# Four-layer attention kernel: shift rows of both self-attention layers by transposes and ACT copies, two table loads and the drains at other places, fewer filler matmuls

## Chip, cores, metric

One core of one Trainium2 chip. The metric is the device time of one execution in microseconds (us). The kernel before: median 621.46 us of 3 runs (621.2 to 622.25).

## What is computed

Four blocks in a row on a small batch: a decoder layer (self-attention, cross-attention, gated feed-forward), a cross-attention followed by a state recurrence over 256 positions, a layer of self- and cross-attention with a feed-forward, and a last cross-attention. Every attention is the same formula with its own heads, key count, bias and mask:

```python
scores = einsum('bhqd,bhkd->bhqk', q, k) * scale   # + ALiBi bias in the first self-attention
attn = softmax(scores, axis=-1)                    # the third attention layer: times triu after the softmax
out = einsum('bhqk,bhkd->bhqd', attn, v)

def step(s, u_t):                                  # the recurrence, 64 states, 2 batches, 256 steps
    s = silu(s @ A.T) + u_t
    return (s, s)
```

Batch 2, 256 queries, width 128; keys are the 256 queries' own positions in the self-attentions and 512 context positions in the cross-attentions.

## The kernel before

The work is cut into 12 **units**, one for each attention layer and batch: layers SA0, CA0, CA1, SA2, CA2, CA3 (SA is self-attention with 256 keys, CA cross-attention with 512) give units 0 and 1, 2 and 3, up to 10 and 11. A unit is cut into **groups** of four heads: group (u, g). For a group TensorE (PE) does, in this order:

- `scores` (L842, in SA0 with a bias matmul L845): q times k into one of three PSUM banks, the `ring`; VectorE (DVE) takes a row maximum from each (L1278). Four items in SA layers, eight in CA layers.
- `shift`: the negated row maxima, split into two bf16 parts (L1286, L1288), are turned and put into two rows of `q_pack`, so that the next matmul subtracts them. Two ways exist, and `direct(gi)` chooses. By DMA: 2 transposes of 8 rows (L859), an ACT copy of 8x256 into `shift_t` (L1127), a DMA from SyncE's (SP) queue into `q_pack` (L790). Direct: 8 transposes of 2 rows (L855), an ACT copy of 2x1024 straight into `q_pack` (L1122), no DMA. Before, 9 of the 44 groups are direct: the first group of eight units, and group (6, 1).
- `step`: transposed scores of 128 keys (L878, in SA0 with L881) into one of two PSUM tiles; ScalarE (ACT) takes the exponential (L1111). In SA2 GpSimd (POOL) masks a copy (`triangle`, L1530).
- `values` (L915; in SA2 L904, L907, L911): probabilities times v, summed in `o_ps`.
- `drain` (ACT copy L1117), `finish` (PE transposes L967, DVE division L1297, L1300).

After its last group a unit goes through a **chain**: output projection (`attnT` L825, `oproj` L983) or, in SA2 and CA2, a round trip through DRAM (`zstore` L797, `zload` L803, `zadd` L1318); then `stats`, `pow`, `norm`, `nT` (PE L825, ACT L1136), in CA0 the gated feed-forward (`glu` L1028, `ffout` L1045), `tokd` (L1366, L1368), and `qproj` (L1007), `qsplit`, `qload` (six DMAs, L738) for unit u+2. Besides these stand the key and value projections of later units: `kproj` (L1007), `vproj` (bias matmuls L819, then L1018), and small items `mod1`, `mod2`, `flag` (L1078 to L1091), `cT` (L995).

The order on all engines is one list, `SCHED`, made by a greedy planner, `schedule()`. It takes from `parts(item)` how long an item holds each engine (a direct shift: PE 0.5, ACT 0.95; by DMA: PE 0.2, ACT 0.35, SP 0.5, DMA 2.0) and from `needs()` what must come first. Every engine runs its part of `SCHED` in order. So a new cost or a new need in one place moves items of any kind elsewhere.

`dense` (L930) and `keep_clock` (L923) are matmuls on constants whose result nobody reads: TensorE does them where it would stand idle. In the units of `BETWEEN` (4, 5, 8, 10) one follows each `scores` item of the first group and three follow its `shift`. The recurrence is the item `scan`: 255 rounds of a PE matmul (L942) and an ACT Silu (L1224) on a sum of 2 columns.

Of the kernel before, what the change touches and what calls it, by code (L numbers as in the profile page):

```python
# [31 lines left out]
ACT = mybir.ActivationFunctionType  # L32
# [93 lines left out]

def direct(gi):

    return GROUPS[gi][0] in AFTER_GAP and GROUPS[gi][1] == 0 or GROUPS[gi] == (6, 1)


BY_DMA = [gi for gi in range(len(GROUPS)) if not direct(gi)]
# [85 lines left out]
def needs():  # L218
# [3 lines left out]
    def line(items, *first):  # L222
        before = list(first)
        for item in items:
            n.setdefault(item, []).extend(before)
            before = [item]
# [86 lines left out]
    for f in range(4):  # L313
        line([("glu", 3, f)], ("ffout", 2))
    line([("relu", 9)], ("ffout", 8))
    line([("win", 4)], ("ffout", 3))
    line([("win", 5)], ("uproj", 4))

# [113 lines left out]
        BANK[_i] = (_k, _uses[_k])  # L432
        _uses[_k] += 1

STEPS_AHEAD = {item: sum(i[0] == "step" for i in SCHED[:n]) for n, item in enumerate(SCHED) if item[0] in ("scores", "dense", "shift")}
IN_CHAIN = {"stats", "pow", "norm", "tokd", "zadd", "outmul"}
CHAIN = {}
_n = [0] * B
# [26 lines left out]
def build_program(nc, x_tok, x_t, ctx_tok, ctx_t, probs, mask, w, cols, rows, toks, ident, dist, slopes, tri, ones, out):  # L465
    with ExitStack() as stack:
# [62 lines left out]
        rs = [sb(f"rs{b}", [128, QT]) for b in range(B)]  # L529
        half = sb("half", [128, 8])  # L530
        q_scale = sb("q_scale", [128, 1])
        half_b = sb("half_b", [128, 4])
        cstats = sb("cstats", [128, 8, 6])
        cmv = sb("cmv", [128, 8, 2])
# [278 lines left out]
        def _(pe):  # L813
# [132 lines left out]
            for item in SCHED:  # L946
# [6 lines left out]
                    dense(WHILE_WRITTEN[item[1:]], STEPS_AHEAD[item])  # L953
                elif kind == "shift":
                    shift(item[1])
                    if GROUPS[item[1]][1] == 0 and GROUPS[item[1]][0] in BETWEEN:
                        dense(3, STEPS_AHEAD[item])
                elif kind == "step":
                    step(item[1])
                elif kind == "values":  # L960
# [134 lines left out]
        def _(act):  # L1095
# [7 lines left out]
            for item in SCHED:  # L1103
# [8 lines left out]
                elif kind == "drain":  # L1112
                    gi = item[1]
                    act.wait_ge(values_done, STEP_AT[(gi, KEYS[UNITS[GROUPS[gi][0]][0]] // 128 - 1)] + 1)
                    if gi >= 2:
                        filled(act, ("finish", gi - 2))
                    nc.scalar.activation(o_sb[gi % 2][:, :], o_ps[:, 0:T], ACT.Copy).then_inc(o_taken, 1)  # L1117
                elif kind == "shift":
                    gi = item[1]
                    src = filled(act, item)  # L1120
# [89 lines left out]
                elif kind == "relu":  # L1210
                    src = filled(act, item)
                    nc.scalar.activation(hT[:, 0, :], src[:, 0:T], ACT.Relu, bias=C("b_f1")).then_inc(free(item), 1)
                elif kind == "win":
                    src = filled(act, item)
                    nc.scalar.activation(hT[:, 0, :], src[:, 0:T], ACT.Identity, bias=C("b_in")).then_inc(free(item), 1)
                elif kind == "uproj":
                    src = filled(act, item)
                    nc.scalar.activation(UT[:, :, UNITS[item[1]][1]], src[0:S_STATE, 0:T], ACT.Copy).then_inc(free(item), 1)
                elif kind == "scan":
                    act.wait_ge(scan_pre, 1)  # L1220
                    for t in range(1, T):
                        if t >= 2:
                            act.wait_ge(scan_h, t - 1)
                        nc.scalar.activation(G[:, t, :], scan_ps[:, (t - 1) * B:t * B], ACT.Silu).then_inc(scan_g, 1)  # L1224
                elif kind == "mod1":
                    src = filled(act, item)
                    nc.scalar.activation(pmean[:, :], src[0:P_PROG, 0:B], ACT.Copy).then_inc(free(item), 1)
                elif kind == "mod2":
                    src = filled(act, item)
                    nc.scalar.activation(modrow[:, :, :], src[0:1, 0:B * 128].rearrange("p (b d) -> p b d", b=B), ACT.Copy).then_inc(free(item), 1)  # L1230
                elif kind == "flag":
                    src = filled(act, item)
                    nc.scalar.activation(flag[:, :], src[:, 0:B], ACT.Copy).then_inc(free(item), 1)
# [418 lines left out]
```

## Time and profile before

| | |
|---|---|
| median of 3 runs | 621.46 us |
| the profiled execution's own time | 627.03 us |
| its span in the trace | 625.2 us |
| 0 to 79 us | units 0 and 1 (SA0) |
| 79 to 173 us | units 2 and 3 (CA0), feed-forward |
| 173 to 247 us | units 4 and 5 (CA1) |
| 247 to 383 us | the recurrence |
| 383 to 460 us | units 6 and 7 (SA2) |
| 460 to 540 us | units 8 and 9 (CA2) |
| 540 to 625 us | units 10 and 11 (CA3) |

Times in rows are microseconds from the start of the span. PE and PEld are TensorE's matmuls and weight loads, SPq is SyncE issuing a DMA. `x8` is a count of instructions; an fp32 matmul stands there as two. A row's end in brackets gives the engine's idle time ahead of it and who ended it. PEclk is the granted TensorE clock: 1.00 is 2.4 GHz, 0.50 is 1.2 GHz.

### The profile page before, as it was taken

Reading aid. Unit: us, or ns where it says so; the run is one execution under the profiler, and the core shown is the slowest. Engines: PE = TensorE matmul, PEld = TensorE weight load, DVE = VectorE, ACT = ScalarE, POOL = GpSimd, SP = SyncE. Lnnn points to the kernel's source line nnn. Section 1 sums busy time; section 2 is a strip of 40 time slices with the busy share of each in tenths; the row PEclk is TensorE's granted clock in tenths of the full one; section 3 lists DMA queues with packets and bytes.
Section 4 is the critical chain, followed back from the end, with each engine's and each line's share of the span. In section 5 each row is a group of like instructions: output and inputs, shape, how many; then the busy total and the mean of one; then the engine's idle time right before and its main releaser. Section 6 shows DMA issues by size and latency. Waiting matters only on the chain.

```text
span 625.2 us, 10448 instructions
## 1 busy us (share of the span) xinstructions
PE 549.7 (88%) x3946; PEld 287.8 (46%) x3946; DVE 308.9 (49%) x810; ACT 266.4 (43%) x578; POOL 123.8 (20%) x123
## 2 busy tenths in 40 slices
PE   4899888999988788999999999878888899799884
PEld 3665543346455243555555555544433334244332
DVE  4846488876267532000000000667577894577772
ACT  1246545564433353333333332255615557046553
POOL 9314500011020105910000000035711002010000
PEclk9999998999888988999999998679998999979997
DMA  5711310000220110000000000230140010200000
GB/s 152 290 52 41 79 53 25 2 2 2 77 51 0 43 35 0 2 1 0 1 2 1 0 1 0 78 79 3 18 86 22 15 19 1 43 1 21 7 11 10
DMA packets 41473, 20.78 MB, mean 33 GB/s; under 512 B 19462, under 2 KB 40511, under 8 KB 41280
## 3 DMA queue, kind: packets, MB, share of 16 engines
q1 hardware_dynamic: 38550, 15.42, 10.2%
q10 hardware_dynamic: 2872, 4.68, 2.1%
q8 instruction: 32, 0.52, 0.4%
q14 instruction: 19, 0.16, 0.1%
HBM read 6.54 MB, written 0.79 MB: 12 GB/s over the span
## 4 chain that ended last, share of the span: by engine, by line
PE 56%; DVE 22%; issue 6%; DMA 6%; ACT 5%; SPq 3%; POOL 1%; DVEq 0%; ACTq 0%; POOLq 0%
PE st_ps L923 13%; DVE rowmax L1278 13%; PE st_ps L942 8%; PE st_ps L878 6%; PE o_ps L915 5%; PE ring L842 5%; PE ring L1007 2%; PE ring L819 2%; SPq L738 2%; ACT probs_e L1111 2%; PE ring L1018 2%; DMA z_scratch<-attn 2%; DMA q_pack<-qp 2%; DVE shift_p L1286 1%; PE ring L967 1%
## 5 line engine op out<-in xcount | busy, mean ns | idle before, releaser
L1278 DVE TENSOR_REDUCE rowmax<-ring 128x1 f32<-128x512 f32 (+1 forms) x288 | 183.5, 683 | 37.0 <-PE ring L842 27.4
L1111 ACT ACTIVATE probs_e<-st_ps 128x1024 f32<-128x1024 f32 x144 | 144.7, 1024 | 93.9 <-PE st_ps L878 78.0
L923 PE MATMUL st_ps<-dist_sb,idb_sb 128*128 128x512 bf16 x268 | 104.4, 397 | 0.0
L1224 ACT ACTIVATE w_sb<-st_ps 64x2 f32<-64x2 f32 x255 | 42.1, 165 | 92.2 <-PE st_ps L942 92.1
L842 PE MATMUL ring<-k_odd,q_pack 96*128 96x256 bf16 (+1 forms) x224 | 64.0, 341 | 14.6 <-issue 4.8
L942 PEld LDWEIGHTS st_ps<-w_sb 64*64 64x64 f32 x508 | 47.7, 131 | 59.2 <-ACT w_sb L1224 59.2
L942 PE MATMUL st_ps<-w_sb 64*64 64x2 f32 x508 | 69.4, 204 | 0.4 <-ACT w_sb L1224 0.4
L1458 DVE TENSOR_TENSOR w_sb<-w_sb 64x512 f32<-64x512 f32 x1 | 0.7, 682 | 135.5 <-ACT w_sb L1224 135.5
L1497 POOL TENSOR_TENSOR rs<-ve,half 128x2 f32<-128x2 f32 x20 | 14.1, 704 | 263.7 <-DVE ve L1349 199.5
L878 PE MATMUL st_ps<-q_pack,k_odd 128*128 128x256 bf16 x320 | 54.8, 285 | 3.0 <-ACT probs_e L1111 2.2
L842 PE MATMUL ring<-k_even,q_pack 96*128 96x512 bf16 x128 | 46.4, 389 | 5.6 <-DVE rowmax L1278 3.6
L1514 POOL TENSOR_TENSOR kf<-kf,kp 128x512 f32<-128x512 f32 x8 | 9.3, 1158 | 176.4 <-ACT kf L1159 176.2
L842 PEld LDWEIGHTS ring<-k_odd,q_pack 96*128 96x128 bf16 x224 | 21.3, 103 | 46.0 <-DVE rowmax L1278 21.2
L915 PE MATMUL o_ps<-probs_e,v_even 128*16 128x256 f32 x512 | 41.6, 402 | 0.3
L878 PEld LDWEIGHTS st_ps<-q_pack,k_odd 128*128 128x128 bf16 x320 | 29.7, 101 | 24.9 <-issue 9.0
L1297 DVE RECIPROCAL rden<-ring 128x8 f32<-128x8 f32 x44 | 8.9, 203 | 61.9 <-PE ring L967 61.8
L878 PE MATMUL st_ps<-q_pack,k_even 128*128 128x256 bf16 x256 | 38.7, 277 | 0.5 <-ACT probs_e L1111 0.5
L878 PEld LDWEIGHTS st_ps<-q_pack,k_even 128*128 128x128 bf16 x256 | 22.1, 98 | 20.3 <-issue 11.0
L915 PE MATMUL o_ps<-probs_e,v_odd 128*16 128x256 f32 (+1 forms) x384 | 28.9, 385 | 0.6
L923 PEld LDWEIGHTS st_ps<-dist_sb,idb_sb 128*128 128x128 bf16 x268 | 26.0, 97 | 6.3 <-issue 2.0
L1122 ACT ACTIVATE q_pack<-ring 2x1024 bf16<-2x1024 bf16 x9 | 9.1, 1011 | 42.4 <-PE ring L855 42.4
L930 PE MATMUL st_ps<-dist_sb,idb_sb 128*128 128x512 bf16 x84 | 26.2, 402 | 0.0
(188 smaller groups left out, 662.3 us busy)
## 6 DMA issues: line engine op xcount, KB each, us to landing
q_pack<-qp SPq DMA_DIRECT2D x72, 64.0 KB, 2.0
k_even<-kp SPq DMA_DIRECT2D x24, 128.0 KB
k_odd<-kp SPq DMA_DIRECT2D x24, 128.0 KB, 2.4
w_sb<-in_w ACTq DMA_DIRECT2D x1, 2048.0 KB
k_odd<-kp SPq DMA_DIRECT2D x18, 64.0 KB
tok_sb<-in_toks ACTq DMA_DIRECT2D x1, 832.0 KB, 7.2
q_pack<-shift_t SPq DMA_DIRECT2D x35, 4.0 KB
ctxT_sb<-in_ctx_t SPq DMA_DIRECT2D x1, 512.0 KB, 6.3
```

Source lines behind the costliest of these rows:

```text
L738: sp.dma_start(q_term(u, n)[:, 0:HEADS[layer] * T].rearrange("p (h t) -> p h t", t=T), qp[b][:, Q_TERM[n], :]).then_inc(q_landed[u], 16)
L819: pe.matmul(dst[:, i * 128:(i + 1) * 128], ones_row[:, :], row_sb[:, ROW[name], :], start=(i == 0), stop=False, skip_group_check=True)
L842: last = nc.tensor.matmul(to, q_rows(u, 0, rows_n)[:, h * T + qt * 128:h * T + (qt + 1) * 128], k_rows(u, 0, rows_n)[:, h * n_keys:(h + 1) ...
L878: last = nc.tensor.matmul(to, k_rows(u, 0, rows_n)[:, h * n_keys + kt * 128:h * n_keys + (kt + 1) * 128], q_rows(u, 0, rows_n)[:, h * T:(h ...
L915: last = nc.tensor.matmul(o_ps[32 * j:32 * j + wide, 0:T], v[:, kt, heads_of(gi)[j], :], e[:, j * T:(j + 1) * T], start=(kt == 0), stop=(k ...
L923: nc.tensor.matmul(st_ps[1][:, 0:512], idb_sb[:, :], dist_sb[:, :, :].rearrange("p t k -> p (t k)"), start=True, stop=True)
L930: nc.tensor.matmul(st_ps[steps % 2][:, 0:512], idb_sb[:, :], dist_sb[:, :, :].rearrange("p t k -> p (t k)"), start=True, stop=True)
L942: nc.tensor.matmul(scan_ps[:, (t - 1) * B:t * B], W("at", S_STATE), G[:, t - 1, :], start=False, stop=(t == T - 1), skip_group_check=True) ...
L1111: nc.scalar.activation(probs_e[n % 3][:, :], st_ps[n % 2][:, :], ACT.Exp, scale=exp_scale(STEPS[n][0])).then_inc(exp_done, 1)
L1224: nc.scalar.activation(G[:, t, :], scan_ps[:, (t - 1) * B:t * B], ACT.Silu).then_inc(scan_g, 1)
L1278: nc.vector.tensor_reduce(rowmax[gi % 2][:, qt, j0:j0 + n], src[:, :].rearrange("p (h k) -> p h k", h=n), AX_X, ALU.max)\
L1497: nc.gpsimd.tensor_tensor(rs[b][:, :], ve[b][:, :], half[:, 0:QT], ALU.pow).then_inc(chain_s[b], 1)
```

## The change

```diff
--- before.py
+++ after.py
@@ -126,7 +126,7 @@
 
 def direct(gi):
 
-    return GROUPS[gi][0] in AFTER_GAP and GROUPS[gi][1] == 0 or GROUPS[gi] == (6, 1)
+    return GROUPS[gi][0] in AFTER_GAP and GROUPS[gi][1] == 0 or UNITS[GROUPS[gi][0]][0] in (SA0, SA2)
 
 
 BY_DMA = [gi for gi in range(len(GROUPS)) if not direct(gi)]
@@ -313,6 +313,10 @@
     for f in range(4):
         line([("glu", 3, f)], ("ffout", 2))
     line([("relu", 9)], ("ffout", 8))
+
+    for u in (0, 2, 6, 8):
+        line([("step", STEP_AT[(GROUP_AT[(u + 1, 0)], 1)])], ("drain", last_group(u)))
+    line([("tokd", 8, "b"), ("finish", GROUP_AT[(9, 2)])])
     line([("win", 4)], ("ffout", 3))
     line([("win", 5)], ("uproj", 4))
 
@@ -432,7 +436,7 @@
         BANK[_i] = (_k, _uses[_k])
         _uses[_k] += 1
 
-STEPS_AHEAD = {item: sum(i[0] == "step" for i in SCHED[:n]) for n, item in enumerate(SCHED) if item[0] in ("scores", "dense", "shift")}
+STEPS_AHEAD = {item: sum(i[0] == "step" for i in SCHED[:n]) for n, item in enumerate(SCHED) if item[0] in ("scores", "dense")}
 IN_CHAIN = {"stats", "pow", "norm", "tokd", "zadd", "outmul"}
 CHAIN = {}
 _n = [0] * B
@@ -529,6 +533,7 @@
         rs = [sb(f"rs{b}", [128, QT]) for b in range(B)]
         half = sb("half", [128, 8])
         q_scale = sb("q_scale", [128, 1])
+        table = sb("table", [128, 2])
         half_b = sb("half_b", [128, 4])
         cstats = sb("cstats", [128, 8, 6])
         cmv = sb("cmv", [128, 8, 2])
@@ -953,8 +958,6 @@
                     dense(WHILE_WRITTEN[item[1:]], STEPS_AHEAD[item])
                 elif kind == "shift":
                     shift(item[1])
-                    if GROUPS[item[1]][1] == 0 and GROUPS[item[1]][0] in BETWEEN:
-                        dense(3, STEPS_AHEAD[item])
                 elif kind == "step":
                     step(item[1])
                 elif kind == "values":
@@ -1115,6 +1118,9 @@
                     if gi >= 2:
                         filled(act, ("finish", gi - 2))
                     nc.scalar.activation(o_sb[gi % 2][:, :], o_ps[:, 0:T], ACT.Copy).then_inc(o_taken, 1)
+                    if gi == GROUP_AT[(5, 1)]:
+
+                        nc.scalar.activation(table[:, 0:1], half_b[:, 0:1], ACT.Silu)
                 elif kind == "shift":
                     gi = item[1]
                     src = filled(act, item)
@@ -1222,6 +1228,8 @@
                         if t >= 2:
                             act.wait_ge(scan_h, t - 1)
                         nc.scalar.activation(G[:, t, :], scan_ps[:, (t - 1) * B:t * B], ACT.Silu).then_inc(scan_g, 1)
+
+                    nc.scalar.activation(table[:, 1:2], half_b[:, 0:1], ACT.Exp)
                 elif kind == "mod1":
                     src = filled(act, item)
                     nc.scalar.activation(pmean[:, :], src[0:P_PROG, 0:B], ACT.Copy).then_inc(free(item), 1)
```

Five things:

1. `direct` is now true for every group of SA0 and SA2: 22 groups of 44 instead of 9. The 13 new ones are 7 in SA0 and 6 in SA2.
2. Two ACT instructions on a new tile `table` (a Silu behind the drain of group (5, 1), an Exp behind the last round of `scan`) make the table loads fall there.
3. The three `dense` matmuls behind the shift of group (u, 0) for u in 4, 5, 8, 10 are gone; those behind each `scores` stay.
4. The last drain of units 0, 2, 6 and 8 must stand ahead of the second step of the next unit.
5. `tokd` of unit 8 must stand ahead of the `finish` of group (9, 2).

Items 1, 4 and 5 change what the planner is told, so `SCHED` changes in three stretches: from unit 0's second group to the end of unit 4's first group, in units 6 and 7 from the shift of (6, 2), and in unit 9. Three places follow; line numbers in rows of the changed kernel are its own (L860 is the direct transposes, L1010 `qproj` and `kproj`, L1021 the value projection, L935 `dense`).

TensorE, the end of unit 0's chain. Before (L825 is `nT` of unit 0, the second L1007 the `qproj` of unit 2):

```order
L825 MATMUL ring<-id_sb,nrm 128x128 x2
L967 MATMUL ring<-id_sb,o_sb 128x128 x2
L1007 MATMUL ring<-cT,w_sb 128x512
L1007 MATMUL ring<-XT,w_sb 128x256
L915 MATMUL o_ps<-probs_e,v_self 16x256 x4
L878 MATMUL st_ps<-q_pack,k_odd 128x256
L881 MATMUL st_ps<-dist_sb,k_odd 128x256
```

Now (L830 is `nT`, L1010 on `XT` the `qproj`):

```order
L998 MATMUL ring<-id_sb,cn 128x128 x4
L860 MATMUL ring<-idb_sb,shift_p 2x128 x8
L1010 MATMUL ring<-cT,w_sb 128x512
L824 MATMUL ring<-row_sb,ones_row 128x128 x4
L1021 MATMUL ring<-w_sb,cT 128x128 x4
L830 MATMUL ring<-id_sb,nrm 128x128 x2
L920 MATMUL o_ps<-probs_e,v_self 16x256 x4
L883 MATMUL st_ps<-q_pack,k_odd 128x256
```

The value projection of unit 4 (L824 on `row_sb`, L1021) stood behind `qproj`, values and a step, and now stands ahead of `nT`; the `finish` (L967) has gone behind `qproj`, and between `nT` and `qproj` stand values and a step.

TensorE, one group of unit 6 to 7. Before (L859 `shift`, L967 `finish`, L842 `scores`, L878 `step`, L904 to L911 `values`):

```order
L859 MATMUL ring<-idb_sb,shift_p 8x128 x2
L967 MATMUL ring<-id_sb,o_sb 128x128 x2
L842 MATMUL ring<-k_odd,q_pack 128x256 x6
L904 MATMUL o_ps<-probs_e,den_sb 16x256 x4
L911 MATMUL o_ps<-probs_m,v_self 16x128 x4
L842 MATMUL ring<-k_odd,q_pack 128x256 x2
L878 MATMUL st_ps<-q_pack,k_odd 128x256 x4
L904 MATMUL o_ps<-probs_e,den_sb 16x256 x4
```

Now (the same items are L860, L970, L847, L883, L909 to L916):

```order
L860 MATMUL ring<-idb_sb,shift_p 2x128 x8
L847 MATMUL ring<-k_odd,q_pack 128x256 x4
L909 MATMUL o_ps<-probs_e,den_sb 16x256 x4
L916 MATMUL o_ps<-probs_m,v_self 16x128 x4
L847 MATMUL ring<-k_odd,q_pack 128x256 x4
L909 MATMUL o_ps<-probs_e,den_sb 16x256 x4
L912 MATMUL o_ps<-probs_e,v_self 16x128 x4
L916 MATMUL o_ps<-probs_m,v_self 16x128 x4
```

The first group of values moved up into the middle of the scores, with two `scores` items ahead of it instead of three, and the `finish` has gone ahead of the shift; the transposes are 8 instead of 2.

TensorE, the first group of unit 4. Before (L825 `nT` of unit 3, L855 the shift, L930 `dense`, L1028 `glu`):

```order
L825 MATMUL ring<-id_sb,nrm 128x128 x2
L842 MATMUL ring<-k_odd,q_pack 128x512
L855 MATMUL ring<-idb_sb,shift_p 2x128 x8
L930 MATMUL st_ps<-dist_sb,idb_sb 128x512 x3
L1028 MATMUL ring<-XT,w_sb 128x256 x4
L878 MATMUL st_ps<-q_pack,k_odd 128x256 x8
L842 MATMUL ring<-k_odd,q_pack 128x512
L1028 MATMUL ring<-XT,w_sb 128x256 x2
L878 MATMUL st_ps<-q_pack,k_odd 128x256 x4
```

Now (L830 `nT`, L1031 `glu`, L860 the shift):

```order
L830 MATMUL ring<-id_sb,nrm 128x128 x2
L847 MATMUL ring<-k_odd,q_pack 128x512
L935 MATMUL st_ps<-dist_sb,idb_sb 128x512
L847 MATMUL ring<-k_odd,q_pack 128x512
L1031 MATMUL ring<-XT,w_sb 128x256 x2
L860 MATMUL ring<-idb_sb,shift_p 2x128 x8
L1031 MATMUL ring<-XT,w_sb 128x256 x2
L847 MATMUL ring<-k_odd,q_pack 128x512
L1031 MATMUL ring<-XT,w_sb 128x256 x2
L883 MATMUL st_ps<-q_pack,k_odd 128x256 x8
L1031 MATMUL ring<-XT,w_sb 128x256 x2
```

The three filler matmuls are gone, one `glu` stands ahead of the shift, and a third ahead of the first steps. Further up, not in these rows, the value projection of unit 9 stands ahead of unit 4's first scores; before, it stood behind the shift of (4, 1). In unit 2 and 3 the items `cT` 5, `mod1`, `mod2`, `flag`, `kproj` 5 and `vproj` 5 now stand between the steps of unit 2; before, they stood among those of unit 3, behind its last scores.

## Rows read from the trace of the kernel before

**Rows 1.** The page, part 1: busy time of each engine.

```profile
PE 549.7 (88%) x3946; PEld 287.8 (46%) x3946; DVE 308.9 (49%) x810; ACT 266.4 (43%) x578; POOL 123.8 (20%) x123
```

**Rows 2.** Windows: busy time (instructions) of each engine in four stretches, PEclk.

```profile
23.00:79.00 56.00, 50.79 (x424) 33.12 (x423) 31.76 (x99) 29.26 (x46) 19.04 (x19) 1.00 0.26 73
79.00:137.00 58.00, 53.52 (x418) 22.49 (x419) 51.26 (x119) 30.15 (x41) 2.96 (x5) 0.97 0.08 22
137.00:169.00 32.00, 30.99 (x244) 19.43 (x236) 14.87 (x46) 17.29 (x28) 5.41 (x8) 0.89 0.11 31
425.00:460.00 35.00, 29.66 (x369) 16.54 (x362) 20.11 (x53) 17.37 (x28) 21.13 (x20) 1.00 0.12 22
```

**Rows 3.** Windows over three stretches at the low clock.

```profile
154.10:160.90 6.80, 6.80 (x34) 5.22 (x34) 1.94 (x6) 1.74 (x4) 1.85 (x2) 0.50 0.01 2
181.40:184.80 3.40, 3.40 (x9) 2.70 (x8) 0.45 (x1) 1.18 (x2) 0.00 (x0) 0.50 0.49 111
546.60:553.40 6.80, 5.93 (x27) 3.29 (x27) 4.15 (x10) 2.30 (x3) 1.45 (x2) 0.50 0.00 1
```

**Rows 4.** Timeline, PE: a shift by DMA, and a direct one.

```profile
25.48 0.27 PE L859 MATMUL ring<-idb_sb,shift_p 128*8 128x128 bf16 x2 [0.24 <-DVE shift_p L1288]
...
180.45 0.61 PE L855 MATMUL ring<-idb_sb,shift_p 128*2 128x128 bf16 x8 [0.87 <-DVE shift_p L1288]
```

**Rows 5.** Groups of ACT by line: count, busy us, mean ns, idle before.

```profile
L1127 ACT ACTIVATE shift_t<-ring 8x256 bf16<-8x256 bf16 x35 | 12.8, 364 | 19.7 <-PE ring L859 19.6
L1122 ACT ACTIVATE q_pack<-ring 2x1024 bf16<-2x1024 bf16 x9 | 9.1, 1011 | 42.4 <-PE ring L855 42.4
```

**Rows 6.** Timeline, PE, at the end of units 0 and 1.

```profile
71.67 0.67 PE L1007 MATMUL ring<-XT,w_sb 128*128 128x256 f32 x2 [0.22 <-ACT XT L1136]
...
74.89 1.16 PE L1018 MATMUL ring<-w_sb,cT 128*128 128x128 f32 x8
...
75.98 0.62 PE L915 MATMUL o_ps<-probs_e,v_self 128*16 128x256 f32 x8
...
76.54 0.28 PE L878 MATMUL st_ps<-q_pack,k_odd 128*128 128x256 bf16 x1
...
77.42 0.38 PE L967 MATMUL ring<-id_sb,o_sb 128*128 128x128 f32 x2
...
78.64 0.82 PE L842 MATMUL ring<-k_even,q_pack 96*128 96x512 bf16 x3 [0.84 <-DMA q_pack<-qp]
```

**Rows 7.** Timeline, PE: filler matmuls behind the shifts of units 4, 8, 10.

```profile
180.99 1.11 PE L930 MATMUL st_ps<-dist_sb,idb_sb 128*128 128x512 bf16 x3
...
466.44 0.82 PE L930 MATMUL st_ps<-dist_sb,idb_sb 128*128 128x512 bf16 x3
...
548.48 1.46 PE L930 MATMUL st_ps<-dist_sb,idb_sb 128*128 128x512 bf16 x3
```

**Rows 8.** Timeline, PE: value projection of unit 9, first steps of group (4, 1).

```profile
197.41 1.15 PE L819 MATMUL ring<-row_sb,ones_row 1*128 1x128 f32 x8
...
200.36 1.77 PE L878 MATMUL st_ps<-q_pack,k_odd 128*128 128x256 bf16 x8
```

**Rows 9.** Timeline, ACT and PE: the first table load, and the first Exp behind the second.

```profile
247.44 1.28 ACT L1224 ACT_TABLE_LOAD   x1
247.52 1.04 PE L937 MATMUL st_ps<-w_sb 64*64 64x512 f32 x2 [0.21 <-issue]
...
248.74 0.17 ACT L1224 ACTIVATE w_sb<-st_ps 64x2 f32<-64x2 f32 x1
...
410.99 1.94 ACT L1111 ACTIVATE probs_e<-st_ps 128x1024 f32<-128x1024 f32 x2 [0.25 <-PE st_ps L878]
```

**Rows 10.** Timeline, SP and PE, in unit 7.

```profile
437.15 0.61 SPq L790 DMA_DIRECT2D q_pack<-shift_t  x1
437.18 0.61 PE L842 MATMUL ring<-k_odd,q_pack 96*128 96x256 bf16 x4 [0.57 <-ACT shift_t L1127]
```

**Rows 11.** Timeline, PE: first scores of unit 10.

```profile
540.37 0.39 PE L842 MATMUL ring<-k_odd,q_pack 96*128 96x512 bf16 x1 [1.17 <-DMA q_pack<-qp]
```

## Prediction, made before any run of the changed kernel

> **What bounds the kernel now.** The page's busy times come first [rows 1]: PE is busy 88% of the span, DVE 49%, ACT 43%, POOL 20%. So most added PE work costs its own length, and most added ACT work costs nothing until PE waits for it. The windows by stage say where this fails [rows 2]. From 23 to 79 us (SA0) PE leaves 5.2 us of 56 free and DVE 24. From 79 to 137 us (CA0) both are nearly full: PE leaves 4.5 us of 58 free, DVE 6.7. From 137 to 169 us PE is full (30.99 of 32) and DVE half empty. From 425 to 460 us (SA2) PE leaves 5.3 of 35. The third thing to see is the granted clock. In nine stretches it is at the low level; three stand in [rows 3]. From 154.1 to 160.9 us PE is busy all 6.8 us at 1.2 GHz, on projections of constant inputs that could have stood anywhere: that stretch costs 3.4 us.
>
> The sum is made against the profiled execution, 627.0 us (span 625.2). The median of the runs shown is 621.46, so its 5.6 us more are not of the program; the change in us is applied to the median.
>
> **Direct shifts.** A shift by DMA takes PE 0.27 us, a direct one 0.61 at the high clock [rows 4]. 13 new ones cost 13 x 0.34 = 4.4 us of PE: 2.4 in SA0, 2.0 in SA2. ACT pays 1.01 - 0.36 = 0.65 us for each [rows 5], 8.5 in all; ACT is half idle in both stages [rows 2], so this counts only where PE waits for the bank that the copy frees. What the change takes away, the DMA and its landing, ended no long wait in SA0: the planner had filled it.
>
> **SA0, +2.4 and +2.0.** Beside the transposes, the chain of unit 0 is the issue. The q of unit 2 leaves PE at 71.67 and unit 2's first scores start at 78.64, 6.97 us later, PE idle 0.84 before them [rows 6]. Now `vproj` 4 stands ahead of that `qproj`: its matmuls took 1.16 us and its bias rows as much, 2.3. Gone from ahead of it are values, a step and a finish: 0.56, 0.88 and 0.38 from start to start [rows 6], 1.8. With 2.4 of transposes `qproj` comes 2.9 us later, at 74.6, and the scores at 81.5. Between them PE now has only the qproj's own 0.7, two values, one step, one finish and `cT` 5, some 3.7 us, and is idle 3.3 instead of 0.84: +2.4. Earlier in SA0 the steps come sooner after their shift and return part of its 5.2 us; I take 0.4, so +2.0.
>
> **CA0, -4.9.** Six items, some 6 us of PE at the high clock, leave the PE-bound stretch 137 to 169 and go among unit 2's steps. If the low stretch at 154.1 goes with them, -3.4 [rows 3]; of the 4.5 us idle between 79 and 137 [rows 2] I take a third as filled, -1.5. The bounds are 0 (the low stretch returns elsewhere, nothing is filled) and -7.9.
>
> **Unit 4, -0.5.** `vproj` 9 now delays unit 4's first scores by 2.3 us, of which DVE's residual and statistics hide 1.2: +1.1. It left a place where it was free: from 197.41 it filled the wait for a shift DMA until 200.36 [rows 8], so nothing returns there. The three fillers took 1.11 us [rows 7], with PE work behind them: -1.1. The `glu` ahead of the shift and the third one ahead of the steps use PE while DVE ends its maxima: -0.5.
>
> **Units 5, 8, 10, -3.05.** The same fillers took 1.46 us at the low clock in unit 10 (unit 5 alike), 0.82 in unit 8 [rows 7]. In units 5 and 10 PE work follows that waits for nothing else: -1.2 and -1.25. In unit 8 the step must wait for the copy of 1.01 us anyway; only scores and maxima come sooner: -0.6. What they covered is the ACT copy, and behind it now stand other PE items; if the clock needed them, see the rivals. Here a rule stands against the change. The Trainium skill (TensorE: Matmul & The Clock Gate, Part 4) says that a transpose does not count as activity for the clock as a matmul does; by it 78 more transposes and 12 fewer matmuls would lower the clock more often, which would turn these units' gain into a loss. The trace bears it out in part: PE was granted the low clock right behind the shift of unit 4, with the fillers in place.
>
> **Table loads, -0.15.** The Silu's load runs 247.44 to 248.72, but PE's matmul for which the Silu waits ends at 247.52 + 1.04 = 248.56, and the Silu starts at 248.74 [rows 9]. So at most 0.18. The new place, behind a drain, has PE transposes and a DVE division to hide 1.28. The Exp's second load is hidden already: the first Exp waited 0.25 us for PE at 410.99 [rows 9]. The skill (ScalarE: Activation LUTs, What ACT_TABLE_LOAD costs) gives 2.66 us for a switch, with a drain; by that the sum would be 1.3 us lower. The trace disagrees: 1.30 us from load to Silu.
>
> **SA2, -1.5.** In the steady groups PE waits 0.57 us for the shift's ACT copy [rows 10], once in 5.05 us; now values stand in between and fill it. Four such waits, -2.3, against +2.0 of transposes: -0.3. The chain of unit 6 gains more: SP issued the last shift's DMA, 0.61 us, right ahead of the z store [rows 10]; it goes, and `finish` stands a step (0.55) earlier: -1.2. Queued behind it are unit 8's q and, on PE, ten fillers; both ends come sooner by about this.
>
> **Unit 9, +0.3.** A step fewer is done when DVE's last maxima of unit 9 end, and PE is full from there. The `tokd` ahead of the `finish` saves DVE some 1.6 us, but `nT` still stands behind unit 9's last finish, so PE covers it. Unit 10's scores wait 1.17 us for q [rows 11] either way.
>
> Sum: 2.4 + 2.0 - 4.9 - 0.5 - 3.05 - 0.15 - 1.5 + 0.3 = -5.4: 621.6 for the profiled execution, **616.1 us** for the median. A measurement of this kernel can tell about 0.2%, 1.2 us, from no change.
>
> **Rivals.**
> *Deeper gain.* Unit 2's and 3's stage takes the projections wholly (-3.0 more) and the q wait does not show (-2.4), unit 4's `glu`s save 1 more: 616.1 - 6.4 = 609.7. For it: 4.5 us idle in [rows 2]. Against: DVE is as full there. 13%.
> *A reordering that nets nothing.* The low stretch comes back in another place (+3.4) and z's gain ends in the ten fillers (+1.2): 620.7. For it: the planner knows no clock. 12%.
> *Slower: PE is the queue for everything in SA0 and SA2.* Place: `qproj` of unit 2 and the transposes. CA0 gives nothing back (+4.9) and the 0.57 waits stay because ACT's longer copy ends later (+2.3): 616.1 + 7.2 = 623.3. It decides once CA0 and SA2 return less than 1.8 us of the 7.2. For it: PE 30.99 of 32 [rows 2]; against: an idle DVE beside it. 12%.
> *Slower: the clock.* Without fillers and with more transposes, a low stretch is added behind each of the four shifts. The shortest is 3.4 us [rows 3], a loss of 1.7; four make 616.1 + 6.8 = 622.9. Three or fewer leave it faster. This is the page's rule above as a mechanism. 8%.
> *The change does not do what it says* holds for the tables alone, and stands in the sum.
>
> **How the numbers follow.** Forecast 55%, deeper 13%, nothing 12%, slower 12% and 8%. Faster by over 0.2%: 68%; within: 12%; slower: 20%. The range goes from 610.5, above most of the deeper case, to 623.0, with the clock's case and not quite PE's.
>
> **What would show it.** Right: L1122's group x22, L1127's x22; unit 2's first scores 2 to 3 us later with 2 to 4 us of idle PE ahead; the end of unit 3's values by 170 us and no low clock on the moved projections; no 0.57 us waits in units 6 and 7; the Silu at once behind its matmul. Wrong: unit 2's scores at 79 or before; values of unit 3 ending at 173 or later; a tenth low stretch of the clock; the copy of 1.01 us among what PE waits for longest.

## The result, and the profile after

The changed kernel takes **641.89 us** (median of 4 runs, 640.44 to 645.29) against 621.33 us before: ratio 1.0337, 95% interval 1.0294 to 1.038. It is slower by 20.6 us, where 5.4 us faster was forecast, and outside the range. The profiled execution took 642.25 us (span 640.4). Against the profiled execution of before the span is 15.2 us longer; the other 5 us are that execution's own, which stood 5.6 us above its median. So where a row below is set against the trace of before, a kernel looks some 5 us better at its end than the medians make it.

In some executions of most of these kernels the clock stays low through the whole recurrence; the comparisons leave these out, and where a profile below fell on one (e4, e9, e10, e12, e14), only its rows up to the end of unit 5 are read, while e8's profile is of a slower execution of 628.35 us that its ratio leaves out.

The page of the changed kernel, part 1 (busy time, share of the span, instructions), and two groups of part 5:

```profile
PE 546.8 (85%) x3991; PEld 288.9 (45%) x4012; DVE 307.2 (48%) x810; ACT 276.3 (43%) x580; POOL 123.7 (19%) x123
...
L1286 DVE TENSOR_REDUCE rowmax<-ring 128x1 f32<-128x512 f32 (+1 forms) x288 | 183.6, 685 | 52.0 <-PE ring L847 42.8
...
L1128 ACT ACTIVATE q_pack<-ring 2x1024 bf16<-2x1024 bf16 x22 | 22.2, 1011 | 49.4 <-PE ring L860 49.2
```

PE is busy 546.8 us, 2.9 less than before [rows 1], in a span 15.2 us longer. These totals mislead: up to unit 3's end, where the loss is, PE is both busy and idle for longer, as the windows below show, and behind it the order has 12 filler matmuls fewer. The copies are 22 of 1.01 us as planned, and they are 9.9 us more for ACT, whose share stays 43%.

Where the time went is read best from one event that both traces have 44 times in the same order, the ACT copy of a group's output (`drain`). The table gives its start at the last group of six units, for before in us, for the others as the difference to before; the last two columns are idle PE and time at the low clock from 23 us to unit 5's last drain (low: 2 x (1 - mean granted clock) x length). The `drain` rows behind unit 1's and unit 3's columns, first before, then in the changed kernel:

```profile
86.79 0.38 ACT L1117 ACTIVATE o_sb<-o_ps 128x256 f32<-128x256 f32 x1
...
169.03 0.38 ACT L1117 ACTIVATE o_sb<-o_ps 128x256 f32<-128x256 f32 x1 [0.74 <-PE o_ps L915]
```

```profile
100.64 0.38 ACT L1120 ACTIVATE o_sb<-o_ps 128x256 f32<-128x256 f32 x1 [0.84 <-PE o_ps L920]
...
184.59 0.38 ACT L1120 ACTIVATE o_sb<-o_ps 128x256 f32<-128x256 f32 x1 [1.81 <-PE o_ps L920]
```

| kernel | unit 0 | 1 | 3 | 5 | 9 | 11 | idle PE | low clock |
|---|---|---|---|---|---|---|---|---|
| before | 60.7 | 86.8 | 169.0 | 236.3 | 531.3 | 615.8 | 23.2 | 20.5 |
| the changed kernel | +2.9 | +13.9 | +15.6 | +14.6 | +16.9 | +15.5 | 31.6 | 34.1 |
| e1 new order, shifts by DMA | +1.1 | +12.5 | +13.8 | +10.8 | +13.7 | +13.8 | 34.2 | 23.9 |
| e2 old order, direct shifts | +3.0 | +3.3 | +1.3 | -1.4 | +1.8 | +1.9 | 23.5 | 10.2 |
| e3 direct rule alone | +3.8 | +4.1 | -0.1 | -2.8 | -3.0 | -3.0 | 24.8 | 3.4 |
| e4 all but the direct rule | +0.2 | +1.8 | +2.9 | +3.2 | | | 27.5 | 23.9 |
| e5 without unit 0's need | +3.6 | +4.0 | +7.1 | +1.8 | +4.3 | +3.6 | 27.6 | 13.6 |
| e6 without any need | +4.7 | +5.1 | +2.2 | -1.4 | -1.1 | -1.8 | 26.0 | 6.8 |
| e15 without needs 0 and 2 | +4.7 | +5.0 | +2.4 | -1.3 | +1.8 | +1.1 | 24.6 | 10.2 |
| e7 projections late | +2.9 | +12.1 | +16.1 | +23.3 | +27.3 | +26.4 | 38.1 | 41.0 |
| e8 before without fillers | 0.0 | 0.0 | +1.5 | -1.2 | +1.6 | +1.6 | 23.0 | 20.5 |
| e9 krest 4 later | +4.2 | +13.6 | +15.8 | +12.9 | | | 31.8 | 27.3 |
| e10 steps back | +4.6 | +12.9 | +15.0 | +15.2 | | | 30.2 | 34.1 |
| e11 vproj 4 later | +2.9 | +9.7 | +13.0 | +11.4 | +12.8 | +11.4 | 30.4 | 27.3 |
| e12 the three moves | +3.4 | +8.8 | +10.8 | +11.0 | | | 29.1 | 30.7 |
| e13 fillers in SA0's waits | +3.1 | +10.9 | +13.4 | +10.4 | +13.1 | +12.8 | 27.9 | 20.5 |
| e14 fillers in SA0 and CA0 | +2.9 | +10.7 | +7.5 | +9.2 | | | 24.2 | 20.5 |
| e16 best of parts | +0.3 | +0.3 | -1.7 | -5.3 | -3.0 | -3.0 | 23.5 | 10.2 |
| e17 moves and fillers | +4.6 | +10.5 | +10.3 | +7.3 | +10.1 | +9.7 | 24.3 | 13.6 |

Each row is one trace. e8 has before's order word for word up to unit 4's first shift, and still stands at +1.5 at unit 3, with 3.4 us more at the low clock in CA0; a difference under 2 us between two rows is not told from this scatter unless several traces repeat it.

All of the loss is there by the end of unit 3, in SA0 and CA0. Of unit 1's +13.9 some 3.6 us are not loss but PE work of unit 2 that now stands ahead of this drain (8 more `scores` items, a shift, two steps, `cT` 5): PE is busy 9.25 us longer up to it, of which 2.4 are transposes and 3.3 the low clock. Ahead of unit 3's last drain PE has the same items in both orders. Windows of the changed kernel from 23 us to unit 1's last drain, from there to unit 3's, and over the four stretches at the low clock in them (PE busy, instructions, granted clock, DMA share, GB/s):

```profile
23.00:100.60 77.60, 66.97 (x548) 0.96 0.23 65
100.60:184.60 84.00, 76.42 (x575) 0.90 0.06 16
...
64.13:67.54 3.41, 3.39 (x16) 0.50 0.56 129
84.61:88.02 3.41, 3.21 (x12) 0.50 0.74 198
105.09:111.92 6.83, 6.09 (x30) 0.50 0.00 1
122.15:132.39 10.24, 10.24 (x44) 0.50 0.14 38
```

The same two windows before:

```profile
23.00:86.80 63.80, 57.72 (x484) 1.00 0.27 77
86.80:169.00 82.20, 77.58 (x597) 0.94 0.07 18
```

Idle PE grew from 10.7 to 18.2 us, **+7.5**. The low clock grew from 10.2 us (6.8 of them in [rows 3]), PE busy in all of them, to 23.9, PE busy in 22.9; half of the busy time is lost: **+6.3**. The seven new shifts of SA0 are **+2.4**. That makes 16.2 where 15.6 were measured; what the other 0.6 are stays open.

Which waits grew shows in the view of waits for PE (us in total, times, longest), the changed kernel from 61 to 184.6 us:

```profile
PE ring L970 <- ACT o_sb L1120: 3.7, 4, 1.5
PE ring L864 <- DVE shift_p L1296: 3.2, 5, 1.4
PE ring L847 <- DMA q_pack<-qp: 1.9, 1, 1.9
PE ring L1010 <- ACT XT L1142: 1.5, 2, 1.0
PE ring L860 <- DVE shift_p L1296: 1.2, 2, 0.9
```

And before, from 58 to 169 us:

```profile
PE ring L859 <- DVE shift_p L1288: 3.0, 6, 0.9
PE ring L842 <- DMA q_pack<-qp: 0.8, 1, 0.8
...
PE ring L967 <- ACT o_sb L1117: 0.3, 1, 0.3
```

The wait of `finish` for the drain is new: 3.7 us in place of 0.3. Two of its parts, in the timeline of ACT, around 62 us and 80 us:

```profile
62.59 1.01 ACT L1128 ACTIVATE q_pack<-ring 2x1024 bf16<-2x1024 bf16 x1 [2.79 <-PE ring L860]
63.62 0.38 ACT L1120 ACTIVATE o_sb<-o_ps 128x256 f32<-128x256 f32 x1
...
80.02 0.63 ACT L1190 ACTIVATE kp<-kf 128x512 bf16<-128x512 f32 x1 [2.62 <-POOL kf L1522]
80.56 1.00 ACT L1114 ACTIVATE probs_e<-st_ps 128x1024 f32<-128x1024 f32 x1
81.46 0.37 ACT L1120 ACTIVATE o_sb<-o_ps 128x256 f32<-128x256 f32 x1
```

and of PE at the same places, with unit 2's `qproj` (77.90) and first scores (84.81):

```profile
61.95 0.55 PE L860 MATMUL ring<-idb_sb,shift_p 128*2 128x128 bf16 x7 [0.92 <-DVE shift_p L1296]
...
64.15 0.66 PE L970 MATMUL ring<-id_sb,o_sb 128*128 128x128 f32 x2 [1.17 <-ACT o_sb L1120]
...
77.90 0.60 PE L1010 MATMUL ring<-XT,w_sb 128*128 128x256 f32 x2
...
79.76 0.27 PE L886 MATMUL st_ps<-dist_sb,k_odd 128*128 128x256 bf16 x1
79.87 0.60 PE L998 MATMUL ring<-id_sb,cn 128*128 128x128 f32 x4
81.98 0.41 PE L970 MATMUL ring<-id_sb,o_sb 128*128 128x128 f32 x2 [1.51 <-ACT o_sb L1120]
...
84.81 1.46 PE L847 MATMUL ring<-k_even,q_pack 96*128 96x512 bf16 x3 [1.87 <-DMA q_pack<-qp]
```

At 62 us the copy of 1.01 us stands ahead of the drain, PE waits 1.17 us, and the clock falls at 64.1. At 80 us the exponential queues behind `krest` 4 (L1190), whose input GpSimd made only at 78.83 + 1.16, behind `cnorm` 5 and two additions of unit 0's chain; PE waits 1.51 for the drain and 1.87 for q, and the clock falls at 84.6.

### The profile page after: what moved, and what is told of

Same layout as the page of the kernel before. It is cut to its first block, busy times and chain, and to the rows that moved or that the text cites. A ratio compares the mean times of both kernels' runs of the same rounds, so it can differ in the third digit from the quotient of the medians.

```text
span 640.4 us, 10535 instructions
## 1 busy us (share of the span) xinstructions
PE 546.8 (85%) x3991; PEld 288.9 (45%) x4012; DVE 307.2 (48%) x810; ACT 276.3 (43%) x580; POOL 123.7 (19%) x123
## 4 chain that ended last, share of the span: by engine, by line
PE 59%; DVE 19%; ACT 6%; issue 6%; DMA 5%; SPq 4%; POOL 1%; DVEq 0%; ACTq 0%; POOLq 0%
PE st_ps L928 12%; DVE rowmax L1286 11%; PE st_ps L947 8%; PE st_ps L883 7%; PE ring L847 6%; PE o_ps L920 6%; SPq L743 3%; PE ring L824 3%; ACT probs_e L1114 3%; PE ring L1010 2%; DMA q_pack<-qp 2%; PE ring L1021 2%; PE ring L860 2%; DVE shift_p L1294 1%; PE ring L970 1%
## 5 line engine op out<-in xcount | busy, mean ns | idle before, releaser
L928 PE MATMUL st_ps<-dist_sb,idb_sb 128*128 128x512 bf16 x252 | 97.7, 394 | 0.1
L847 PE MATMUL ring<-k_odd,q_pack 96*128 96x256 bf16 (+1 forms) x224 | 64.3, 340 | 15.0 <-DMA q_pack<-qp 6.1
L883 PE MATMUL st_ps<-q_pack,k_odd 128*128 128x256 bf16 x320 | 56.9, 292 | 4.7 <-DMA q_pack<-shift_t 2.7
L847 PE MATMUL ring<-k_even,q_pack 96*128 96x512 bf16 x128 | 46.8, 401 | 5.8 <-DVE rowmax L1286 2.9
L1128 ACT ACTIVATE q_pack<-ring 2x1024 bf16<-2x1024 bf16 x22 | 22.2, 1011 | 49.4 <-PE ring L860 49.2
L883 PEld LDWEIGHTS st_ps<-q_pack,k_odd 128*128 128x128 bf16 x320 | 30.2, 104 | 26.1 <-issue 8.0
L847 PEld LDWEIGHTS ring<-k_odd,q_pack 96*128 96x128 bf16 x224 | 21.0, 102 | 44.7 <-DVE rowmax L1286 19.1
L883 PE MATMUL st_ps<-q_pack,k_even 128*128 128x256 bf16 x256 | 39.2, 279 | 0.5 <-ACT probs_e L1114 0.5
L883 PEld LDWEIGHTS st_ps<-q_pack,k_even 128*128 128x128 bf16 x256 | 22.0, 99 | 22.1 <-issue 13.6
L970 PE MATMUL ring<-id_sb,o_sb 128*128 128x128 f32 x88 | 18.3, 290 | 13.1 <-ACT o_sb L1120 12.5
L1120 ACT ACTIVATE o_sb<-o_ps 128x256 f32<-128x256 f32 x44 | 16.8, 381 | 28.6 <-PE o_ps L920 22.5
```

Of the source, the lines that this page charges most:

```text
L847: last = nc.tensor.matmul(to, q_rows(u, 0, rows_n)[:, h * T + qt * 128:h * T + (qt + 1) * 128], k_rows(u, 0, rows_n)[:, h * n_keys:(h + 1) ...
L883: last = nc.tensor.matmul(to, k_rows(u, 0, rows_n)[:, h * n_keys + kt * 128:h * n_keys + (kt + 1) * 128], q_rows(u, 0, rows_n)[:, h * T:(h ...
L928: nc.tensor.matmul(st_ps[1][:, 0:512], idb_sb[:, :], dist_sb[:, :, :].rearrange("p t k -> p (t k)"), start=True, stop=True)
L970: last = nc.tensor.transpose(dst[:, qt * 128:(qt + 1) * 128], o_sb[gi % 2][:, qt * 128:(qt + 1) * 128], id_sb[:, :])
L1128: nc.scalar.activation(shift_rows(gi), src[0:2, :].bitcast(BF16).rearrange("p (h t) -> p h t", t=T), ACT.Copy).then_inc(free(item), 1)
```

## Experiments

### Order or shift

e1 keeps the changed order word for word and emits only the old groups as direct; e2 keeps the old order and emits all 22 as direct. Both split the rule for the planner from the rule for the engines.

```diff
+def planned_direct(gi):
+    return ...   # e1: the new rule; e2: the old one
-        "shift": [...] if kind == "shift" and direct(item[1]) else [...]
+        "shift": [...] if kind == "shift" and planned_direct(item[1]) else [...]
```

> The changed kernel with its order of items kept word for word, but only the 9 old groups emitted as direct shifts; the 13 others go by DMA again. Theory ORDER (the loss of about 20 us comes from where the new order puts projections, steps and drains in SA0 and CA0, so that PE and DVE starve): stays 13 to 20 us above the kernel before, 634 to 641, since the order is the same and only 4.4 us of transposes go. Theory COPY (each direct shift puts 0.34 us more on PE and a 1.01 us ACT copy ahead of a drain or an exponential, 13 times, and the waits from that are the loss): within 5 us of the kernel before, 617 to 626. Theory CLOCK (fewer fillers and more transposes lower the clock, wherever items stand): in between, and the low stretches at 64 to 133 us go.

> The kernel before with its order kept word for word (its planner still plans 9 direct shifts), but all 22 groups emitted as direct shifts. ORDER: +2 to +6 us (4.4 us of transposes, less where a wait for the DMA goes), 623 to 628. COPY: +10 us or more, 631 and above, with finish waiting for drains behind the 1.01 us copies. CLOCK (transposes lower it): +8 or more, with low stretches in SA0.

e1: 1.0292 of before (1.0249 to 1.0335). e2: 1.0103 (1.0076 to 1.013). ORDER is right: the new order with the old shifts has nearly the whole loss, and the 13 direct shifts in the old order cost 1.0%, 6 us, near the 4.4 us of transposes. COPY and CLOCK in their general form fall: e2 has the same copies and transposes, and the clock was low for 10.2 us up to unit 5's end, where before had 20.5. The prediction weighed what the Trainium skill (TensorE: Matmul & The Clock Gate, Part 4) says of transposes, that they do not count as activity for the clock as matmuls do. In e3 the seven new direct groups of SA0 run, and the windows up to unit 3's last drain are at full clock, so no run here shows the added transposes lowering it:

```profile
23.00:90.85 67.85, 60.93 (x532) 1.00 0.26 72
90.85:168.90 78.05, 73.02 (x597) 1.00 0.07 18
```

### Which edit made the order

```diff
 # e3: before, and only
-    return ... or GROUPS[gi] == (6, 1)
+    return ... or UNITS[GROUPS[gi][0]][0] in (SA0, SA2)
 # e4: the changed kernel, with this line as before
```

> The kernel before with the rule of direct shifts alone, planner included; no drain and tokd needs, tables and fillers as before. Tells which edit moved the items. ORDER by direct shifts: slower by 12 to 20 us, near the changed kernel. ORDER by the drain needs: within 5 us of the kernel before.

> The changed kernel with the old rule of direct shifts, planner included: drain and tokd needs, table loads and missing fillers stay. ORDER by the drain needs: slower by 8 to 18 us. ORDER by direct shifts, or COPY: about the kernel before or faster, 616 to 622, since the fillers' 1 to 3 us go (the trace of the changed kernel shows units 5 and 10 shorter by 1.7 and 1.3 us).

e3: 1.0028 (0.9991 to 1.0064). e4: 1.0125 (1.0075 to 1.0175). Neither the direct rule nor the rest of the change (needs, table loads, missing fillers) makes the loss alone: together they give 3.4%, apart 0.3 and 1.3%. e4's drains stand at +1.8 at the end of unit 1, where e1, with the same shifts and both edits planned, has +12.5.

```diff
 # e5: the changed kernel, and
-    for u in (0, 2, 6, 8):
+    for u in (2, 6, 8):
 # e15: for u in (6, 8)
 # e6: no drain need, and no tokd need
```

> The changed kernel without one of its four drain needs, that of unit 0 (step 1 of unit 1 need not wait for unit 0's last drain). With it gone the planner puts the steps of unit 1 back where they stood, and the six projections (cT 5, mod1, mod2, flag, kproj 5, vproj 5) back behind unit 3's last scores. If this one need is the seed of the loss (NEED 0): 14 to 20 us below the changed kernel, 622 to 628. If the three other needs carry it: less than 5 us below the changed kernel.

> The changed kernel without its five needs (four drains, tokd); its order is that of the run with the rule of direct shifts alone, so what differs from that run is the fillers and the table loads. NEED 0: like the run before this one within 3 us. The fillers' gain read in the trace of the changed kernel (1.7 + 1.3 us in units 5 and 10) says 2 to 3 us below the run with direct shifts alone, 620 to 624; the rule on the clock (missing matmuls lower it) says level or above.

> The changed kernel without the drain needs of units 0 and 2; those of 6, 8 and tokd stay. Up to the end of unit 5 its order is that of the run without needs. So: level with that run up to there (drains within 3 us of the kernel before), and then 1.5 to 2.5 us more in SA2 from the need of unit 6: 1.003 to 1.008 of the kernel before. If unit 6's need costs nothing: 1.000 to 1.003.

e5: 1.0102 (1.0043 to 1.0161). e6: 1.0024 (0.9966 to 1.0081). e15: 1.0104 (1.0052 to 1.0155). Unit 0's need is the seed: without that one line more than half of the 20.6 us go, 10.8 by the medians (641.89 to 631.13), 14.6 by the ratios, 11.9 by the last drain. That unit 2's need costs anything is not shown: e5 and e15 have the same ratio, and the 2.4 us between their last drains are of two traces alone. The needs of 6 and 8 with `tokd` cost 2.9 us by the last drain (e15 against e6; the intervals overlap). Of these 1.7 are unit 8's need and not `tokd`: from unit 8's last drain to that of unit 9's first group it is 7.99 us in all six traces without unit 8's need and 9.72 in all eight with it that are read so far down. That need moves the steps of just this group behind unit 8's last drain, while the items that `tokd` moves all stand further down; from there to unit 9's last drain it is 16.16 without and 16.22 with it. e6 has e3's order and lacks the fillers, and gains nothing on it that the runs show; more on that below.

### The six projections between unit 2's steps

```diff
+    for item in (("cT", 5), ("mod1",), ("flag",)):
+        line([item], ("scores", GROUP_AT[(3, 3)], 7))
```

> The changed kernel with all its needs, and three more: cT 5, mod1 and flag (and with them mod2, kproj 5, vproj 5) behind unit 3's last scores, where they stood before; SA0's order stays word for word. Theory STARVED DVE (those projections between unit 2's steps leave DVE 12 us without scores while the later PE-bound stretch is shortened by as much): 2 to 6 us below the changed kernel, 635 to 640, and SA0's 12 us stay. If the six items carry most of the loss: 10 us or more below. If they were a gain, as predicted: above the changed kernel.

e7: 1.0419 (1.0366 to 1.0472), slower than the changed kernel. STARVED DVE falls. The view that had suggested it is real: in the changed kernel DVE has nothing to do for 12.09 us while those projections run at the low clock, from 123 to 132 us,

```profile
133.15 1.29 DVE L1286 TENSOR_REDUCE rowmax<-ring 128x1 f32<-128x512 f32 x2 [12.09 <-PE ring L847]
...
125.18 2.08 PE L1010 MATMUL ring<-cT,w_sb 128*128 128x512 f32 x2
127.18 2.07 PE L824 MATMUL ring<-row_sb,ones_row 1*128 1x128 f32 x8
129.18 2.08 PE L1021 MATMUL ring<-w_sb,cT 128*128 128x128 f32 x8
```

but it does not decide. With the items late the drains at unit 3 are level (+16.1 against +15.6), and at unit 5 8.7 us later. Moving them early was a gain, as predicted.

### Three moves in SA0

Items were moved in the finished list, everything else word for word.

```diff
 # e9
+move(("krest", 4), ("step", at(1, 2, 0)))
 # e10
+move(("step", at(1, 0, 1)), ("values", at(0, 3, 0)))
+move(("step", at(1, 1, 0)), ("drain", GROUP_AT[(0, 3)]))
 # e11
+move(("vproj", 4), ("qsplit", 2))
 # e12: all of them
```

> The changed kernel, order untouched but for one item: krest 4 (an ACT copy that waits for GpSimd's kf, behind cnorm 5) stands behind step 0 of group (1, 2), not ahead of step 1 of group (1, 1), whose exponential queues behind it on ACT. Theory ACT QUEUE: the exponential at 80.56 in the changed kernel (its matmuls ended at 79.06) comes 1.5 us sooner, drain, finish and values of group (1, 0) with it: 1.5 to 4 us below the changed kernel. Theory STEPS: 0 to 1.5 us.

> The changed kernel, two items put back to where they stood before: step 1 of group (1, 0) behind values 0 of (0, 3), step 0 of (1, 1) behind the drain of (0, 3). Theory STEPS (with step 1 of unit 1 held back ACT has no exponential for 10.6 us, 57.6 to 68.2, and all values and steps of unit 1 come behind unit 2's first scores): 6 to 12 us below the changed kernel, last drain of unit 1 at 90 to 96 instead of 100.6. Theory ACT QUEUE or Q WAIT: under 4 us.

> The changed kernel with the value projection of unit 4 behind qproj of unit 2, as before. Theory Q WAIT, the prediction's term: q of unit 2 leaves 2.3 us sooner and the 1.9 us of idle PE before unit 2's scores go: 1.5 to 2.5 us below the changed kernel. If the wait for q is not what bounds (steps of unit 1 are still missing): 0 to 1 us.

> The three moves together, nothing else changed. If they are the whole of SA0's excess over transposes: last drain of unit 1 at 90 to 92 and 9 to 13 us below the changed kernel, 629 to 633, what is left being transposes and units 2 and 3. If the excess is spread over more of the order: 5 to 8 us below.

e9: 1.0304 (1.0256 to 1.0353). e10: 1.0279 (1.0215 to 1.0343). e11: 1.0271 (1.0216 to 1.0327). e12: 1.0262 (1.0206 to 1.0318). STEPS fell: the steps put back move unit 1's last drain by 0.9 us only (13.9 to 12.9), not by 5 to 11. ACT QUEUE moves it 0.3: what the exponential gains is lost at the next wait, PE's for q ahead of unit 2's first scores, which is 3.57 us in e9 where the changed kernel has 1.87.

```profile
84.52 0.82 PE L859 MATMUL ring<-k_even,q_pack 96*128 96x512 bf16 x3 [3.57 <-DMA q_pack<-qp]
```

`vproj` 4 is the largest, 4.2 us (13.9 to 9.7): the wait for q is gone from the waits of 60 to 100 us,

```profile
PE ring L982 <- ACT o_sb L1132: 2.9, 2, 1.7
PE ring L872 <- DVE shift_p L1308: 1.2, 2, 0.9
PE ring L859 <- DVE rowmax L1298: 0.6, 2, 0.3
```

and so are both low stretches of SA0 (6.8 us, worth 3.3). In CA0 e11 has 20.5 us at the low clock, and at unit 3 2.6 of the 4.2 us are left; by the medians, 641.89 to 639.15, it gains 2.7. All three moves give 5.1 at unit 1 (13.9 to 8.8), and CA0 keeps its 17.1 us at the low clock.

### Fillers in the new waits

```diff
+FILL = {("shift", 5): 3, ("shift", 6): 3, ("finish", 3): 4, ("finish", 4): 1, ("scores", 8, 0): 6}
 # e14 also ("shift", 9): 2, ("shift", 10): 3, ("qproj", 3): 4, ("shift", 11): 6
 # e17: e12 and e14 together
...
+                if item in FILL:
+                    dense(FILL[item], STEPS_AHEAD[item])
```

> The changed kernel, order untouched, with 17 filler matmuls (same form as the kernel's own) in five waits of PE in SA0: ahead of the shifts of (1, 1) and (1, 2), the finishes of (0, 3) and (1, 0), and unit 2's first scores. Theory CLOCK (idle PE in SA0 brings the low stretches at 64.6 and 85.1, each 3.4 us long): both go, last drain of unit 1 at 96 to 98.5 instead of 100.6, 2 to 4 us below the changed kernel. Theory IDLE (the low clock is a by-product that costs little): 0 to 1 us above it, from fillers that outlast their wait.

> As the run before, with 15 more fillers in four waits of PE in CA0, ahead of the shifts of (2, 1), (2, 2) and (2, 3) and of qproj 3. Theory CLOCK: of the 17 us at the low clock between 105 and 133 most go too, 6 to 11 us below the changed kernel, 631 to 636. Theory IDLE: level with it or above, 641 to 645.

> The changed kernel with the three moves of SA0 (vproj 4 behind qproj 2, krest 4 behind step 0 of group (1, 2), two steps back) and the fillers of SA0 and CA0 in PE's waits, nothing else. If moves and clock are two separate parts of the loss (5 us by the drains at the end of unit 1, and 5 to 6 us by the clock in CA0): last drain of unit 3 at 172 to 175 instead of 184.6, and 8 to 12 us below the changed kernel, 629 to 634. If the two are one thing: no better than the fillers alone, 632 to 636.

e13: 1.0309 (1.0267 to 1.035). e14: 1.0209 (1.0136 to 1.0283), from two executions, 632.55 and 635.81 us. e17: 1.0247 (1.0197 to 1.0298). These kernels give PE more to do than the changed one, and e14 and e17 are faster than it: e14's interval ends below its 1.0294, and e17's six executions, 635.96 to 637.09 us, all lie below its fastest, 640.44, though the ends of the intervals touch. For e13 the intervals overlap and the trace must tell. Windows of e14 to the same two drains:

```profile
23.00:97.50 74.50, 68.43 (x568) 1.00 0.24 69
97.50:176.50 79.00, 73.83 (x588) 0.98 0.06 17
```

32 fillers turned 18.2 us of idle PE into 11.2, and 23.9 us of low clock into 3.4; unit 3's last drain came at 176.5 instead of 184.6, 8.1 us sooner. In CA0 the same items in the same order take, with 15 fillers more, 79.0 us instead of 84.0. So the low clock is a cause and not a by-product, and it comes with the new waits: filled, they bring it no more. e13 shows the same for SA0 alone: both low stretches gone, 3.0 us at unit 1's last drain, and CA0 left with 17.1 us low as before. The parts do not add: e17 is no better than e14, and its trace has 10.2 us at the low clock in CA0.

### The gains by themselves

```diff
 # e8: before, and
                     shift(item[1])
-                    if GROUPS[item[1]][1] == 0 and GROUPS[item[1]][0] in BETWEEN:
-                        dense(3, STEPS_AHEAD[item])
 # e16: e8, both table loads, and
-    return ... or GROUPS[gi] == (6, 1)
+    return ... or GROUPS[gi] == (6, 1) or UNITS[GROUPS[gi][0]][0] == SA2
```

> The kernel before without the three filler matmuls behind the shifts of units 4, 5, 8, 10, nothing else. The prediction: -3 to -4 us, 617 to 621. The rival by the clock: +1 us or more, with a low stretch behind a shift.

> The kernel before with three parts of the change: direct shifts in SA2 alone (planner included), both early table loads, and the fillers behind the shifts gone. SA0 to CA1 keep their order. From the runs: fillers -3.4 us (0.9945), SA2 -1.5 us by the drains of the run with direct shifts alone, tables -0.2: 617 to 621, 0.989 to 0.996 of the kernel before. If parts do not add, because the clock falls elsewhere: 0.997 to 1.003.

e8: 0.9945 (0.9899 to 0.999). e16: 1.0014 (0.9974 to 1.0053). The fillers' going is a gain alone, -0.55% where -3 to -4 us were forecast, but its interval nearly reaches 1, and no other run bears it out: e6 differs from e3 by it and the table loads and stands level (1.0024, 1.0028), and e16 can't be told from no change. No version here beats the kernel before by an amount that stands clear.

## Why the prediction was wrong

- **Direct shifts, +4.4 and ACT hidden.** Near in size: e2 is +1.0%, 6 us. But ACT was not hidden everywhere: one of the copies stands ahead of a drain (62.59 to 63.60), and PE waited 1.17 us.
- **SA0, +2.0 for the wait for q.** This is the first step that failed, by what stood ahead of it. `qproj` came at 77.90, not 74.6, and the scores at 84.81, not 81.5, with PE idle 1.87 and not 3.3. The sum had `qproj` 2.9 us later, by the order and the durations of PE alone; it came 6.2 later. PE's idle time from 23 us to `qproj` grew by 1.8 (4.4 to 6.2), with waits of 0.80, 0.92 and 1.17 us among it, and the low stretch from 64.2 us costs 1.7; both stood in the sum at nothing. So did, behind `qproj`, the exponential behind `krest` 4 and the second low stretch, and up to unit 1's last drain the loss is some 10 us (13.9 less 3.6 of unit 2's work) where the sum had 4.4. That `vproj` 4 was the item to name is borne out by e11 (4.2 us).
- **CA0, -4.9.** This step has the wrong sign. From unit 1's drain to unit 3's the change is +1.7, and with the 3.6 us of work that now stands ahead of unit 1's drain +5.3; at unit 3's last drain the sum had -0.5 and the trace +15.6. The low stretch of 154 us was counted as gone with the items that ran in it (-3.4). It was no property of theirs: in e2, with before's order word for word, they run at the high clock, and in the changed kernel, with PE waiting oftener ahead of them, low stretches of 17.1 us stand in CA0 against 10.2, the longest on the moved items. "A third of 4.5 us idle filled" was +3.0 of idle instead (4.6 to 7.6). The move itself was a gain (e7).
- **Unit 4, -0.5; unit 5, -1.2.** +0.7 and -1.7 (drains +15.6, +16.3, +14.6). The sum of the two is -1.0 for -1.7, with low stretches that move from one trace to the next, so neither size is told.
- **Table load, -0.15.** As forecast. PE's matmul ends at 263.24 + 1.04 = 264.28, and the Silu starts at 264.31, 0.03 behind it instead of 0.18; the load stands at 251.30 behind the drain.

```profile
251.30 1.28 ACT L1123 ACT_TABLE_LOAD   x1
...
263.24 1.04 PE L942 MATMUL st_ps<-w_sb 64*64 64x512 f32 x2 [0.20 <-issue]
...
264.31 0.17 ACT L1230 ACTIVATE w_sb<-st_ps 64x2 f32<-64x2 f32 x1 [1.18 <-PE st_ps L942]
```

- **SA2 -1.5, unit 8 -0.6.** From unit 6's first drain (+14.3) to unit 8's last (+15.1) the change loses 0.8 us. The direct rule alone gains 0.9 there (e3: -2.1 to -3.0), e6 1.1, and with unit 6's need it is gone (e15: +0.2 to +0.1); all of these are within the scatter of single traces. The waits for the shift's copy did shrink, from 1.7 us in three to 0.3 in one (425 to 460 us before, 440 to 475 now), but PE now waits 2.5 us in two for DVE's maxima (`shift_p`) where it waited 0.4, and the sum had nothing for that.
- **Unit 9, +0.3.** +1.8 (unit 8's last drain +15.1, unit 9's +16.9). All but 0.06 us of it is there at unit 9's first group (7.99 us from drain to drain before, 9.72 now), from the steps that unit 8's need holds back. `tokd`, which the sum weighed, costs nothing that shows.
- **Unit 10, -1.25.** -1.2 (drains +16.9, +15.7).
- **The rivals.** The clock was among them, and put behind the four shifts that lost their fillers, at 8%. There it did nothing that the runs show (e8). It acted where the change made PE wait. The prediction's sign "a tenth low stretch" could not tell it either: the trace of before has eleven low stretches over its whole span, not nine, and the changed kernel twelve; what grew is their time up to unit 3. "PE is the queue for everything" named the place, SA0 and CA0, but priced busy PE alone: up to unit 3's last drain PE is busy 8.1 us more, most of it the low clock, and idle 7.5 more, which that rival had at nothing. The range ended at 623.0 because every rival was priced as one mechanism with full engines around it; none had new waits and the clock together.

What stays open: why the clock falls in one execution and not in the next with the same order, and what makes up the last 7.5 us that e14 still has at unit 3, beyond 2.4 us of transposes. Unit 0's need without the other needs and without the direct rule was not run. That unit 0's need does its harm by the waits listed above is shown for the q wait (e11) and the clock (e13, e14); for the rest of the order it is read from the trace.

## What to carry to other kernels

Where a greedy planner writes the order, a rule that looks local (one step behind one drain) is a new program: two parts of a change that cost 0.3% and 1.3% alone cost 3.4% together, and each needs its own measurement. When such an order is costed by hand, walk the engines against each other, not PE's list alone, and look for items that wait for a slow producer in front of items that others wait for. Price a new short wait of TensorE by its length and by the low clock that may follow, and do not book a low stretch as removable with the instructions that happened to run in it.

## What was not expected of the hardware

The same kernel scatters with the clock: of 14 runs of the kernel before in one session the fastest took 617.75 us at a mean granted clock of 0.967 and the slowest 629.73 us at 0.947. In SA0 of the changed kernel no wait of PE was longer than 1.87 us, and yet low stretches stood behind its waits of 0.80, 0.92 and 1.17 us (from 64.2 us) and of 1.51 and 1.87 us (from 84.6 us). 32 filler matmuls in nine such waits of SA0 and CA0, PE work that nobody reads, made the changed kernel 1.2% faster (641.89 to 634.18 us). Identical projections of constants ran at the low clock before (154 to 161 us), and in e3, at the same place in the order, at the high one.
